# A vision tower in one kernel: fewer unread products from the twelfth step on, and one 256-column embedding product

**Profiler page.** How to read it: one execution, slowest core, us unless ns; L and a number is a source line. 1 busy time by engine, 2 the same in 40 slices (tenths; PEclk the granted TensorE clock), 3 DMA queues, 4 the chain that set the end, 5 groups by cost and what they waited for, 6 DMA issues and landing times.

```text
span 220.4 us, 4621 instructions
## 1 busy us (share of the span) xinstructions
PE 167.0 (76%) x1492; PEld 116.5 (53%) x1492; DVE 126.3 (57%) x459; ACT 88.8 (40%) x261; POOL 96.5 (44%) x129
## 2 busy tenths in 40 slices
PE   0898999998999999999995969999996555510000
PEld 0334556665666677766663848898884333300000
DVE  1433544577577788887687825776766232239321
ACT  2002386667466677777632025655551101000000
POOL 4002411135355555566667601333310377777760
PEclk9999999999999999999999999999999999985555
DMA  6999999999999964510010177879536112124320
GB/s 244 401 302 347 269 311 407 412 415 351 383 352 306 304 199 142 143 48 24 27 36 32 56 200 223 272 240 298 160 93 194 39 51 60 48 63 136 102 84 23
DMA packets 29357, 42.96 MB, mean 195 GB/s; under 512 B 2896, under 2 KB 21520, under 8 KB 28048
## 3 DMA queue, kind: packets, MB, share of 16 engines
q1 hardware_dynamic: 26320, 35.27, 48.9%
q0 software_dynamic: 3008, 7.34, 11.0%
HBM read 24.45 MB, written 18.15 MB: 193 GB/s over the span
## 4 chain that ended last, share of the span: by engine, by line
PE 40%; POOL 16%; DMA 15%; SPq 14%; issue 8%; DVE 2%; ACT 1%; POOLq 1%; DVEq 0%
POOL X L1114 13%; DMA X<-xp 10%; SPq L332 9%; PE bank L601 7%; PE scores L491 5%; PE bank L593 4%; PE conv_counts L426 3%; SPq L310 3%; PE conv_counts L548 3%; PE scores L480 3%; PE scores L614 3%; POOL expert_rows L1086 2%; PE conv_counts L614 2%; PE bank L466 2%; DMA expert_rows<-ys 2%
## 5 line engine op out<-in xcount | busy, mean ns | idle before, releaser
L1114 POOL DMA_INDIRECT X<-expert_rows,slots x32 | 30.5, 954 | 22.5 <-DMA expert_rows<-ys 13.0
L1086 POOL DMA_INDIRECT expert_rows<-xrow,slots x32 | 32.2, 1006 | 18.2 <-POOL RS L1074 9.8
L426 PE MATMUL conv_counts<-X,W 128*128 128x512 f32 x48 | 27.2, 674 | 8.1 <-DVE W L803 6.5
L712 ACT ACTIVATE qm<-bank,bqm,C 128x128 f32<-128x128 f32 x64 | 24.1, 460 | 5.0 <-PE bank L459 5.0
L995 DVE TENSOR_TENSOR hT<-bank,gs 64x256 f32<-64x256 f32 x34 | 14.5, 427 | 13.7 <-ACT gs L772 13.3
L491 PEld LDWEIGHTS scores<-vg,ST 64*64 64x64 f32 x512 | 16.2, 134 | 9.1 <-issue 8.3
L548 PE MATMUL conv_counts<-W 128*128 128x256 f32 x74 | 20.6, 390 | 0.0
L1102 POOL DMA_DIRECT2D expert_rows<-ys x12 | 9.1, 760 | 26.2 <-DVE ys L1009 26.2
L1073 POOL TENSOR_TENSOR VE<-MV,EPS 128x3 f32<-128x3 f32 x20 | 3.9, 197 | 34.0 <-ACT ysq L669 19.0
L1074 POOL TENSOR_TENSOR RS<-VE,mhalf 128x3 f32<-128x3 f32 x20 | 17.7, 883 | 1.7 <-POOL VE L1073 0.2
L764 ACT ACTIVATE xbT<-bank 128x512 f32<-128x512 f32 x17 | 10.2, 597 | 19.7 <-PE bank L593 19.6
(11 more groups left out here) (131 smaller groups left out, 344.7 us busy)
## 6 DMA issues: line engine op xcount, KB each, us to landing
expert_rows<-EW SPq DMA_DIRECT2D x16, 512.0 KB, 9.2
X<-xp SPq DMA_DIRECT2D x12, 512.0 KB, 9.0
xb<-expert_rows SPq DMA_DIRECT2D x16, 256.0 KB, 4.3
expert_rows<-ys POOLq DMA_DIRECT2D x12, 256.0 KB, 3.7
expert_rows<-EW SPq DMA_DIRECT2D x2, 1024.0 KB, 12.1
EW<-w SPq DMA_DIRECT2D x4, 512.0 KB, 4.3
EW<-wp SPq DMA_DIRECT2D x3, 640.0 KB, 6.4
XE<-xe SPq DMA_DIRECT2D x4, 384.0 KB, 10.1
```

The source lines that it names most:

```text
L426: mm = nc.tensor.matmul(CONV[:, :], w, x, start=(j == 0), stop=(j == NCH + 1))
L712: nc.scalar.activation(qm[:, t % 2, m], QK[:, 0:P], ACT.Identity, bias=bqm[:, m:m + 1], scale=head[:, m:m + 1])
L1086: pool.indirect_dma_start(buf, bass.IndirectOffsetOnAxis(ap=slots[:, k, t:t + 1], axis=0), xrow[:, t % XR], None).then_inc(sent[t % XR], 16)
L1114: pool.indirect_dma_start(pr[:, t, k], None, buf, bass.IndirectOffsetOnAxis(ap=slots[:, k, t:t + 1], axis=0)).then_inc(pr_in[t], 16)
```

**Old kernel.**

| what | value |
|---|---|
| time, median of 3 executions | 226.29 us (224.12 to 226.9) |
| the profiled execution's own time | 222.32 us |
| its span in the profile | 220.4 us |
| TensorE matmul busy | 167.0 us (76%), 1492 instructions |
| TensorE weight load busy | 116.5 us (53%) |
| VectorE busy | 126.3 us (57%) |
| ScalarE busy | 88.8 us (40%) |
| GpSimd busy | 96.5 us (44%) |
| unread products (L548) | 74 matmul instructions, 20.6 us busy |
| chain of waits, by engine | PE 40%, POOL 16%, DMA 15%, SPq 14%, issue 8% |

**Reference program.**

```python
# 1. patch embedding: five shifted copies of x, a 16x16 convolution, layer norm, dense
xs = concatenate([x, *shift4(x)], -1)
y = conv(xs, conv_w, stride 16) + conv_b
h = layernorm(y, eps=1e-3) * gamma + beta
h = h @ dense_w + dense_b
# 2. gated retention, 8 heads, inside each image of 16 tokens
q, k, v = x @ wq.T + bq, x @ wk.T + bk, x @ wv.T + bv        # x = layernorm(h)
scores = einsum('bihd,bjhd->bhij', q, k) / 4 * decay
h = h + silu(x @ wg.T + bg) * einsum('bhij,bjhd->bihd', scores, v)
# 3. mixture of experts: 64 experts, the best 2 of each token, at most 256 rows each
top_scores, top_idx = top_k(sigmoid(xf @ gate_w.T), 2)       # xf = layernorm(h)
buf[expert, place of the token in its expert] = token
y = (silu(buf @ w1) * (buf @ w3)) @ w2
h = h + shared(xf) + weighted sum of the token's two rows of y
```

**Patch.** Two things. First, an unread product is no longer issued in the first slot of the steps i = 11 to 16, nor in the third slot of step i = 16; the second slot of these steps, all three from i = 17 on, and the 12 behind the loop stay. That is 7 of 37 products, or 14 of the 74 instructions. Second, the two embedding products become one of 256 columns: VectorE copies the centring matrix beside the centred dense weights (CW) once at the start, and TensorE waits for that copy ahead of the loop.

```diff
-        WD = sb("WD", [P, P])
+        CW = sb("CW", [P, 2 * P])
+        WD = CW[:, P:2 * P]
...
                 y = yT[:, t // TG % 2, t % TG * P:(t % TG + 1) * P]
-                nc.tensor.matmul(A[:, 0:P], y, center, start=True, stop=True)
-                nc.tensor.matmul(A[:, P:2 * P], y, WD[:, :], start=True, stop=True).then_inc(y_ps, 1)
+                nc.tensor.matmul(A[:, 0:2 * P], y, CW[:, :], start=True, stop=True).then_inc(y_ps, 1)
...
             pe.wait_ge(wd_ready, 1)
+            pe.wait_ge(center_ready, 1)
             pe.wait_ge(cvec_ready, 1)
...
             def idle_product(i, n):
 
-                if i == NT - TG - 1 and n == 0:
+                if i == NT - TG - 1:
                     pe.wait_ge(yT_ready, NG)
                 nc.tensor.matmul(CONV[:, 0:2 * P], W[:, 0], W[:, 1:3], start=True, stop=True)
...
                 if g >= NG:
-                    return idle_product(i, n)
+                    if n == 1 or i > NT:
+                        idle_product(i, n)
+                    return
...
-                if i >= NT:
+                if i > NT:
                     idle_product(i, 2)
...
-            nc.scalar.activation(WD[:, :], QK[:, 0:P], ACT.Copy).then_inc(wd_ready, 1)
+            nc.scalar.activation(WD, QK[:, 0:P], ACT.Copy).then_inc(wd_ready, 1)
...
             dve.wait_ge(c_in, 16)
+            nc.vector.tensor_copy(CW[:, 0:P], center).then_inc(center_ready, 1)
             nc.vector.tensor_copy(before[:, :], before_f).then_inc(before_ready, 1)
```

More of the change, by code:

```diff
@@ L228, in tower @@
         ones_set = sem("ones_set")
+        center_ready = sem("center_ready")
         w_ready, wd_in_ready, wd_ps, wd_ready, cvec_ready, bqm_ready, before_ready = (sem(n) for n in (
```

**Outcome.** Run time went down by 1.5%.

| what | before | after |
|---|---|---|
| median of 10 executions each | 225.74 us | 220.53 us |
| ratio of after to before, 95% interval | | 0.9854 (0.9802 to 0.9907) |
| the profiled execution's own time | 222.32 us | 218.7 us |
| its span | 220.4 us | 216.9 us |
| unread products, instructions and busy time | 74, 20.6 us | 60, 16.3 us |

The medians are over all ten executions and the ratio over the fast ones alone, as some executions of either kernel run in a slower state, so the medians lie further apart than the ratio says. The ratio stands for a gain of about 226 x 0.0146 = 3.3 us, between 2.1 and 4.5 us. TensorE's share of the chain rose for a reason of its own: the chain before runs over input transfers and their issue up to 55 us, and the one after mostly over TensorE from 25 us on.

What follows compares the result with a forecast made beforehand. TensorE was taken to set the pace in these steps, with VectorE's 0.41 us wait limiting the gain. 226.3 - 2.5 (unread products) - 0.2 (merged embedding) = 223.6 us, range 221.0 to 226.2.

Steps and rivals of the forecast that it cites:

- The size in the loop: Six first-slot unread products removed ahead of the attention products: 4 x 0.41 + 2 x 0.43 = 2.5 us gained.
- The seventh product: Third slot of step i = 16: 0.52 us removed, but a 0.30 us wait for VectorE replaces it; counted as nothing.
- The merged embedding: Two embedding products made one: 0 to 0.1 us in five TensorE-bound steps around 55 to 78 us, 0.2 us in all.
- the sum: Whole-kernel forecast: 226.3 us less 2.5 us for removed products and 0.2 us for the joined embedding, giving 223.6 us.
- what limits the gain is VectorE: In the loop steps: VectorE's only plain wait, 0.41 us, caps what four of the six steps can come down.
- Behind the loop: GpSimd's sends, row loads and expert groups follow in a chain and should only start earlier; no gain of their own.
- The way to the other side: Last steps: granted clock halves, five steps of about 4.7 us double, time about 247 us; slower given 0.07.

**Why the prediction was right, and where its reason was wrong.**

**The main cause.** The gain comes from six unread products that stood on TensorE's own line in the loop. With the products left out and the embedding as before, the kernel ran at 0.9834 (0.9754 to 0.9915) of the time before and its loop, from the first slot of the twelfth step to the attention of the eighteenth, took 28.81 us instead of 31.19. With both parts of the change it is 28.79 us, and with the merged embedding alone 31.14 us. A product in the first slot was not filler in a gap: it took 0.43 us of a step of 5.15 us in which TensorE was busy for 4.96 us of every 5. The forecast was 2.7 us (1.2%) in all; the ratio of 0.9854 stands for 3.3 us, between 2.1 and 4.5.

**The size in the loop: right.** The forecast was 2.5 us for the six products and nothing for the seventh; the chain shows 2.40 us in all. By step: the slot of the twelfth step gave 0.54 us, the steps between successive attentions then 0.27, 0.45, 0.45, 0.45 and 0.25 us, and the last one nothing. The two short ones, which I had put at 0.41 to 0.43 us, are steps in which TensorE then stood 0.18 us for ScalarE's normalised tile at its second transpose (0.29 us in the chain, 0.11 us in the steps between). The first slot, put at 0.41 us, gave more: its product had held the chain for 0.55 us. The errors nearly cancel.

**The seventh product: right in the number, in part for another reason.** I had counted nothing for it, as a wait for VectorE's gated product (0.30 us) would take its place. The step from the seventeenth to the eighteenth attention does take 5.13 us after and 5.12 us before. But with that wait the way from the attention to the scores products is shorter, 102.70 - 102.23 = 0.47 us instead of 105.93 - 105.20 = 0.73. What takes it back stands behind: the scores products hold the chain for 0.66 us instead of 0.59, and the second transpose for 0.29 us instead of 0.11, as it waits for ScalarE's tile again.

**The merged embedding: near nothing, and less than the sum had.** I had put it at 0 to 0.1 us a step, 0.2 us in all over five steps around 55 to 78 us; the chain has four there. The two products held the chain for 0.42 + 0.22 us, the one for 0.63 us: the same columns pass through the array, and with two instructions where there were four, 0.01 us is saved a step. By the Trainium skill (TensorE: Matmul & The Clock Gate, section "Wait — 56ns, not 53.3ns?") a matmul at the full clock costs its columns and a fixed 2.5 ns; two fewer would by that estimate save 5 ns. This trace's 0.01 us agrees within its rounding. The merge-only kernel's time was 0.9944 (0.9895 to 0.9994) of that before; its steps explain about 0.1 us of those 0.6%, half of the 0.2 us in the sum, and the rest stays open.

**What limits the gain: wrong.** The step of the argument that failed is "what limits the gain is VectorE". I had read its one wait of 0.41 us as all the room that a step had, so that a step could not fall under 5.15 - 0.41 = 4.74 us. It fell to 4.70 us, which is what TensorE's own line leaves (5.15 - 0.43 - 0.01 = 4.71); some 0.3 us of that line is no work but comes of waiting for ScalarE's copy of the transposes: the router product holds the chain for 0.43 us where it held it for 0.17 in the convolution part. Right behind that stands another loop: TensorE's q and k products, ScalarE's evacuations of q, k, v and the gate and its two normalisations, the transposes, ScalarE's copy of them, the router product, and the next q and k. With the product that adds the bias to v and the gate left out, 0.11 us of TensorE's work a step, the step took 4.68 to 4.69 us, and TensorE stood 0.10 us of it for ScalarE's normalised tile. With two operations taken from VectorE as well (0.08 and 0.17 us where VectorE's line is the chain) it stayed at 4.68 to 4.69 us while VectorE waited 0.3 us a step. With ScalarE's copy of v (about 0.15 us) left out instead it fell to 4.58 to 4.59 us. VectorE alone turns round in 4.64 us and comes third. The number came out near by luck, because three limits lie within 0.06 us of each other, not because the right one was named.

**Behind the loop: only in part as said.** The part from the attention of the eighteenth step to the first expert rows moved forward unchanged (21.41 and 21.46 us). But the profiled execution after lost 1.0 us at the first expert groups, where its clock was halved (0.50, where the one before shows 1.00), gained 1.5 us on the last expert store (2.76 us against 4.24) and 0.6 us ahead of the loop. None of the three is shown to come from the change. The half clock also fell in the merge-only kernel, which keeps all the products. The store took 2.76 and 2.77 us with either half of the change alone, and 4.24 us in the one profile before only. The time to the attention of the twelfth step was 77.51 us in the changed kernel and 78.45 us in one that differs from it only behind the loop. So of the 3.5 us between the two profiled spans, 2.4 are shown to be the change.

**The way to the other side** was that fewer products let the clock fall inside the loop. It did not: 1.00 from 92 to 97 us with TensorE busy 4.96 us of 5.

**What to carry to other kernels.**

An unread product that is there to fill time can cost its full length where the work behind it has its inputs ready, as in the first slot here (0.43 us a step); in the second slot the same product ends with the copy that the next product waits for. Look at what the next instruction waits for, and take out those that stand in front of work that could start. When one engine's wait looks like the room for a gain, follow the other loops through the step as well: an engine whose waits are all on another engine can be part of a closed loop that is just as full. And split the difference of two profiles by stretch before crediting it, since here 1.0 us one way and 1.5 us the other lay in places that the change did not touch.

**What was unexpected of the hardware.**

TensorE's clock fell to its lower level for some us between 115 and 135 us in the profiles of the changed kernel and of the six other variants that were run, in different places, and not in that of the kernel before. One profile does not say that the kernel before is free of it: its mean granted clock was 0.947 there and 0.915 to 0.949 over thirteen later executions, and the profile with the products alone, which has the fall, has 0.936. Ahead of each fall the matmuls were thin: in the changed kernel TensorE worked 0.95 us of the 3 us from 125 to 128. But the kernel before has such a gap as well (0.17 us busy from 128 to 130) and kept 1.00. By the Trainium skill (TensorE: Matmul & The Clock Gate, section "What's actually happening") the clock gate goes by how busy the engine has been recently. These rows agree in that each fall came after a thin stretch, but not every such stretch brought one. Where it fell on the first expert groups of the changed kernel, their first two turns took 5.19 us, against 4.19 to 4.80 us at the full clock in three other profiles; where it fell on the products behind the loop, these became the work that the experts waited for.
